# Two narrow attentions: stacked queries and keys in another row order, fetched as nine transfers for each side

## The chip, the cores and the metric

One Trainium2 chip. The program runs on all 8 of its cores at once; four cores share one batch element and compute most of the layers in full, each for itself. The time is that of the slowest core, in device microseconds. TensorE (PE) multiplies matrices, VectorE (DVE) and ScalarE (ACT) work on elements, GpSimd (POOL) helps out, SyncE (SP) issues nearly all transfers.

## The reference

A decoder of four layers, each with a self attention, a cross attention and a feed-forward part, 512 tokens of 128 features. The change touches the self attentions of layers 1 and 2. Both have 16 heads of 8 features; the second adds a learned bias that depends on the distance between query and key, clipped at 64:

```python
# layer 1
q, k, v = (split_heads(x @ w) for w in (w_Q, w_K, w_V))      # 16 heads of 8
scores = jnp.einsum('bhtd,bhsd->bhts', q, k) / jnp.sqrt(8)
attn = jnp.einsum('bhts,bhsd->bhtd', softmax(scores), v)
# layer 2
qh = qh / math.sqrt(8)
scores = jnp.einsum('bhid,bhjd->bhij', qh, kh)
rel = jnp.clip(pos[None, :] - pos[:, None], -64, 64) + 64
bias_r = jnp.einsum('bhid,rd->bhir', qh, rel_pe)
bias = jnp.take_along_axis(bias_r, rel, axis=-1)
out = jnp.einsum('bhij,bhjd->bhid', softmax(scores + bias), vh)
```

## The kernel before

The kernel keeps the activations as 128 features by 512 tokens in SBUF. Each layer is a row of *stages*. A stage (Core.stage, L138) is one block of instruction streams, one for each engine, and all engines meet at its end (line 145 in the profile). A fetch (Core.fetch, L162) issues nothing by itself: it appends its transfers to a list, and the next stage that is opened puts the whole list at the head of SP's stream (line 151), each transfer with a semaphore increment of 16 of its own. Who needs the data waits for that semaphore.

A head has 8 features, and a float32 product of q and k is made from bfloat16 parts. split_rows (L1343) splits qT and kT into three parts each, whose sum is the float32 value, and stores the parts in DRAM, ordered part, feature, head, token. stack_heads (L1376) then has a stack of 72 rows for each side: nine pairs of a query part i and a key part j, times 8 features. One matmul over the 72 rows gives all nine products of the parts at once. Before the change row 24i + 8j + d of the stack holds feature d of query part i, and in the keys' stack of key part j. fetch_heads (L1391) brings a range of heads of one side from DRAM into the stack: the queries with three transfers, each replicating one part three times over 24 rows, the keys with one transfer that replicates all three parts three times over 72 rows.

l1_attn (L1630 and on) asks for heads 0 to 3 of both sides, opens place_values' stage (L1423: a clear by POOL, small copies by DVE), asks for heads 4 to 15 and runs narrow_attention (L1446). There a step is one head and one block of 128 queries: a score matmul (L1516), a maximum (L1589), an exponential (L1563), four transposes (L1525), a copy (L1490), and once in a while the product with the values (L1531). Sixteen steps make a quad of four heads. The argument arrived says ahead of which quad TensorE waits for which fetch. The scores of three steps run ahead.

l2_attn (L2289 and on) asks for all 16 heads of the queries, then splits the relative table rel (72 rows: the 8 features repeated nine times) in a stage, then builds rel_stack from it in another, with a mask keypart that picks for each row of the stack the part that the row needs. Then it asks for the keys and opens a long stage: 64 bias matmuls of queries and rel_stack (L2349), copies of their results into rows by ACT and DVE (L2360, L2370), 32 stores of rows to DRAM by SP (L2395), and reads of the first windows, which pick the bias at the right distance (L2384). The last such read closes SP's stream. The buffer rows holds two blocks of 128 queries; the third waits until the first is stored. narrow_attention follows and waits for the keys.

Of the kernel before, what the change touches and what calls it, by code (L numbers as in the profile page):

```python
# [18 lines left out]
P = 128  # L19
# [17 lines left out]
H16, D8 = 16, 8  # L37
PAIRS = 9
# [7 lines left out]
REL = 64  # L46
# [3 lines left out]
EXT = 384  # L50


def shape_constants(share):

    p = np.arange(P)
    c = {}
# [2 lines left out]
    c["centre"] = np.eye(P) - 1.0 / P  # L59
    c["head64"] = (p[:, None] // D64 == p[None, :] // D64) * 1.0  # L60
    c["headmask"] = (p[:, None] // D8 == np.arange(H16)[None, :]) * D8 ** -0.5
    c["keypart"] = (p[:PAIRS * D8, None] // D8 % 3 == np.arange(3)[None, :]) * 1.0
    c["pick2"] = (p[:, None] // D64 == np.arange(2)[None, :]) * 1.0
    c["modulo32"] = (p[:96, None] % 32 == np.arange(32)[None, :]) * 1.0

# [21 lines left out]
    i, j = p[:, None] % WIN, np.arange(LOOK)[None, :]  # L87
    band = (j >= i) & (j <= i + WIN)
    c["band"] = np.stack([np.where(band & ((j >= WIN) | (p[:, None] >= WIN)), 0, -BIG), np.where(band, 0, -BIG)], 1)
    i = p[:, None]  # L90
# [558 lines left out]
def by_block(outT, W, srcT, func=None, scale=1.0, bias=None, n=N):  # L649

    m = W.shape[1]
    return [plain(outT[0:m, a:min(a + BLK, n)], [(W[:], srcT[0:W.shape[0], a:min(a + BLK, n)])], func, scale, bias)
            for a in range(0, n, BLK)]
# [722 lines left out]
def stack_heads(core, mem, qT, kT):  # L1376

    nc = core.nc  # L1380
    core.count += 1
    sides = list(zip(("queries", "keys"), (qT, kT)))
    stacks = [core.buffer(mem, [PAIRS * D8, H16, a.shape[-1]], n, BF16) for n, a in sides]
    layer = core.count
    tag = lambda side, first: f"{sides[side][0]}{first}_{layer}"
    with ExitStack() as inner:
        parts = [core.buffer(inner, [P, 3, a.shape[-1]], "parts", BF16) for _, a in sides]
        spread = [nc.dram_tensor(f"{n}_parts_{layer}", (3, D8, H16, a.shape[-1]), BF16, kind="Internal").ap() for n, a in sides]
        split_rows(core, P, [(parts[0], qT), (parts[1], kT)], [[spread[side][i].rearrange("d h n -> h d n") for i in range(3)] for side in range(2)])

    def fetch_heads(side, first, last):  # L1391
        stack, part = stacks[side][:, first:last, :].rearrange("c h n -> c (h n)"), spread[side][:, :, first:last, :].rearrange("i d h n -> i d (h n)")
        if side:
            pairs = [(stack, part.rearrange("i d m -> (i d) m").unsqueeze(0).broadcast_to([3, 3 * D8, part.shape[-1]]))]
        else:
            pairs = [(stack[3 * D8 * i:3 * D8 * i + 3 * D8], part[i:i + 1].broadcast_to([3, D8, part.shape[-1]])) for i in range(3)]
        core.fetch(tag(side, first), pairs)

    return stacks, fetch_heads, lambda side, first: core.fetched[tag(side, first)]


QUAD = 4
# [227 lines left out]
def l1_attn(core):  # L1630

    with ExitStack() as mem:
        sb = lambda shape, name="work": core.buffer(mem, shape, name)
        W = core.weights("l1a", mem, l1_attn_weights)
        core.need("l1a")
        qT, kT, v, o = sb([P, N], "qT"), sb([P, N], "kT"), sb([P, TILES, P], "v"), sb([P, TILES, P], "o")
        products(core, by_block(qT, W["w_Q"], core.xT, None, D8 ** -0.5) + by_block(kT, W["w_K"], core.xT)
                 + [plain(v[:, t, :], [(core.xT[:, P * t:P * t + P], W["w_V"])]) for t in range(TILES)])
        (q, k), fetch_heads, arrived = stack_heads(core, mem, qT, kT)
        for side in range(2):  # L1640
            fetch_heads(side, 0, QUAD)
        values = place_values(core, mem, v)
        for side in range(2):
            fetch_heads(side, QUAD, H16)
        narrow_attention(core, 1, S, SELF_KEYS, lambda h, t: (q[:, h, P * t:P * t + P], k[:, h, :]), values, o,
                         act_copies=2,
                         arrived={0: [arrived(side, 0) for side in range(2)], 1: [arrived(side, QUAD) for side in range(2)]})
        turn_tokens(core, qT, o)
        normalise(core, core.xT, [(core.const["centre"], core.xT), (core.const["centre"], qT)], XBLOCKS)

# [638 lines left out]
def l2_attn(core):  # L2289
# [5 lines left out]
    with ExitStack() as mem:  # L2295
# [13 lines left out]
        values = sb([P, TILES, H16, SLOT], "values")  # L2309
        (q, k), fetch_heads, arrived = stack_heads(core, mem, qT, kT)  # L2310
        fetch_heads(0, 0, H16)

        rel_parts, rel_stack = sb([PAIRS * D8, 3, EXT], "rel_parts", BF16), sb([PAIRS * D8, EXT], "rel_stack", BF16)
        split_rows(core, PAIRS * D8, [(rel_parts, rel)])
# [12 lines left out]
            return (window[:, quad % 2, :, t, :], bass.AP(scratch, t * P * H16 * EXT + quad * QUAD * EXT + P - 1, [[H16 * EXT - 1, P], [EXT, QUAD], [1, WINDOW]]))  # L2327

        first_window = [nc.alloc_semaphore(f"first_window_{t}") for t in range(TILES)]
        fetch_heads(1, 0, H16)  # L2330
        with ExitStack() as inner:
            rows = core.buffer(inner, [P, 2, H16, EXT], "rows")
            with core.stage("bias_done", "out_by_act", "out_by_dve", "stored_even", "stored_odd", "edges_kept", "cleared", "ones_set", "values_placed") as \
# [66 lines left out]
        def parts(h, t):  # L2400
# [5 lines left out]
            if b < S:  # L2406
# [5 lines left out]
                         arrived={0: [arrived(1, 0)]})  # L2412
# [488 lines left out]
def layouts(inputs):  # L2901

    a = {n: np.asarray(v) for n, v in inputs.items()}
    i = {}
# [37 lines left out]
    A = lambda n: a["L2_attn_" + n]  # L2942
    i["L2_attn_W"], i["L2_attn_Wo"] = A("in_proj_weight").T, A("out_w").T
    bias = A("in_proj_bias").reshape(3, P)
    i["L2_attn_vec"], i["L2_attn_bv"] = np.stack([bias[0], bias[1], A("out_b")], 1), bias[2]
    i["L2_attn_rel"] = np.tile(A("rel_pe")[np.clip(np.arange(EXT) - (P - 1), 0, 2 * REL)].T, (PAIRS, 1))
    i["L2_ffn_W"] = a["L2_ffn_W_experts"].transpose(2, 0, 1)
    i["L2_ffn_router"], i["L2_ffn_b_router"], i["L2_ffn_b_experts"] = a["L2_ffn_W_router"].T, a["L2_ffn_b_router"], a["L2_ffn_b_experts"]
    i["L3_attn_w_qkv"], i["L3_attn_w_gates"], i["L3_attn_w_out"] = a["L3_attn_w_qkv"], a["L3_attn_w_gates"], chunks(a["L3_attn_w_out"])
# [12 lines left out]
    i = {n: np.ascontiguousarray(v) for n, v in i.items()}  # L2962
# [30 lines left out]
```

## Time and profile before

| | us |
|---|---|
| median of 3 runs | 1490.94 |
| lowest, highest | 1489.86, 1490.95 |
| profiled execution | 1484.13 |
| its span, core 1 (slowest) | 1482.3 |
| spans of the 8 cores | 1458.1 to 1482.3 |
| granted TensorE clock, core 1 | 0.833 |

The profiled execution is one run of the program, recorded by the hardware profiler; its span runs from the first to the last instruction of a core. Busy times of an engine are what its instructions took. A wait names the engine or the transfer whose signal came last. Issues of transfers on SP have the time that SP took for the issue; the transfer itself runs on up to 16 DMA engines. The granted clock is the share of TensorE's full speed that the chip allowed.

### The profile page before, as it was taken

To read this page: it belongs to the slowest core of one execution; us is meant where nothing else is said; L and a number is where in the kernel's file an instruction comes from. 1 tells how busy PE (TensorE), PEld (TensorE's weight loads), DVE (VectorE), ACT (ScalarE), POOL (GpSimd) and SP (SyncE) were. 2 spreads that over 40 slices of the span, in tenths; PEclk is the share of its full clock that TensorE was granted. 3 is DMA by queue.
4 is the path that set the end of the run, shared out by engine and by line. 5 is a ranking of instruction groups with operands and counts; after the bars stand their busy time and mean duration, and the time that the engine had idled before them with its cause. 6 is when DMAs were issued, how large, how long until landed. Compare 5 with 4: busy or idle time off the path is not lost. (4 is left out here: it accounts for less than half of the span.)

```text
span 1482.3 us, 30682 instructions; the slowest of 8 cores (1458.1 to 1482.3 us)
## 1 busy us (share of the span) xinstructions
PE 1156.1 (78%) x11732; PEld 812.6 (55%) x11732; DVE 819.6 (55%) x1944; ACT 733.9 (50%) x1426; POOL 285.6 (19%) x220
## 2 busy tenths in 40 slices
PE   4797789994797957888899988997353878769774
PEld 2695565663454634666666666666222446527653
DVE  4442244553683436777778777883244974335342
ACT  3211341112684724776777767774233876515332
POOL 1220000000000035454555545550000000010000
PEclk8685597886697978999999999997655998869875
DMA  2000009001100013525353444331177304000000
GB/s 59 11 1 1 1 25 295 3 1 34 52 1 1 1 65 97 150 74 162 88 151 99 111 122 113 80 88 30 47 194 214 115 1 141 35 1 1 1 0 3
DMA packets 58834, 98.87 MB, mean 67 GB/s; under 512 B 9303, under 2 KB 35665, under 8 KB 57377
## 3 DMA queue, kind: packets, MB, share of 16 engines
q1 hardware_dynamic: 57457, 96.40, 22.7%
q8 instruction: 95, 1.56, 0.5%
q10 hardware_dynamic: 1232, 0.50, 0.2%
q14 instruction: 50, 0.41, 0.1%
HBM read 73.09 MB, written 23.79 MB: 65 GB/s over the span
## 5 line engine op out<-in xcount | busy, mean ns | idle before, releaser
L1525 PE MATMUL ps<-work,prob 128*128 128x128 f32 (+1 forms) x768 | 125.7, 291 | 16.6 <-ACT prob L1563 8.3
L1525 PEld LDWEIGHTS ps<-work,prob 128*128 128x128 f32 (+1 forms) x768 | 99.6, 153 | 58.2 <-ACT prob L1563 35.5
L2245 POOL TENSOR_TENSOR rows<-rows,sined 128x1024 f32<-128x1024 f32 x48 | 113.1, 2357 | 85.7 <-DVE sined L2143 85.7
L210 ACT ACT_TABLE_LOAD x80 | 102.6, 1283 | 31.4 <-PEq L145 30.1
L1872 PE MATMUL ps<-Wqkv,shifted 128*128 128x512 f32 x192 | 98.2, 636 | 23.5 <-DVE sined L2143 19.2
L1589 DVE TENSOR_REDUCE top<-ps 128x1 f32<-128x512 f32 (+1 forms) x128 | 72.8, 581 | 63.5 <-PE ps L1516 63.5
L1436 POOL MEMSET values<- 77x1024 f32 (+1 forms) x3 | 3.7, 1233 | 499.1 <-PEq L145 499.1
L1563 ACT ACTIVATE prob<-ps,top 128x154 f32<-128x154 f32 (+1 forms) x192 | 83.8, 495 | 21.8 <-DVE top L1589 21.4
L2240 POOL TENSOR_TENSOR rows<-rows,lengths 128x1024 f32<-128x1024 f32 x48 | 91.1, 1901 | 13.7 <-DVE lengths L2117 12.1
L1516 PE MATMUL ps<-keys,queries 72*128 72x512 bf16 x128 | 54.3, 434 | 44.5 <-DMA keys<-keys_parts 26.1
L1490 ACT COPY turned<-ps 128x512 f32<-128x512 f32 (+1 forms) x128 | 73.8, 578 | 23.1 <-PE ps L1525 22.7
L2141 DVE TENSOR_TENSOR rows<-ps,table 128x1024 f32<-128x1024 f32 x48 | 58.8, 1224 | 34.3 <-ACT square L2033 34.3
L1280 ACT ACTIVATE gated<-ps 128x512 f32<-128x512 f32 x36 | 21.5, 598 | 93.2 <-PE ps L1237 93.2
L2033 ACT ACTIVATE square<-ps 128x1024 f32<-128x1024 f32 x48 | 48.8, 1016 | 36.7 <-PE ps L1872 36.6
L1872 PEld LDWEIGHTS ps<-Wqkv,shifted 128*128 128x128 f32 x192 | 33.9, 197 | 53.7 <-issue 28.0
L1940 PE MATMUL ps<-turned,by_window 64*64 64x32 f32 x3072 | 51.9, 221 | 14.2 <-issue 7.7
L2170 DVE TENSOR_REDUCE top<-ps 128x16 f32<-128x1024 f32 x24 | 29.4, 1224 | 58.3 <-PE ps L1917 58.3
L1940 PEld LDWEIGHTS ps<-turned,by_window 64*64 64x64 f32 x3072 | 48.6, 136 | 20.4 <-ACT turned L2066 11.7
L2148 DVE TENSOR_REDUCE lengths<-square 128x16 f32<-128x1024 f32 x48 | 58.0, 1208 | 0.0
L1900 PE MATMUL ps<-work,rows 128*128 128x128 f32 x384 | 54.5, 276 | 3.3 <-ACT queries L2052 2.1
L1293 DVE TENSOR_TENSOR hidden<-ps,gated 128x512 f32<-128x512 f32 x36 | 24.9, 691 | 57.7 <-ACT gated L1280 57.7
L1880 PE MATMUL ps<-Wqkv,shifted 128*128 128x512 f32 x96 | 51.1, 657 | 7.1 <-DVE sined L2143 7.1
(540 smaller groups left out, 2685.6 us busy)
## 6 DMA issues: line engine op xcount, KB each, us to landing
by_window<-values_of_tokens SPq DMA_DIRECT2D x48, 512.0 KB, 6.2
values_of_tokens<-values SPq DMA_DIRECT2D x24, 512.0 KB, 4.2
Wqkv<-in_L_ffn_Wqkv SPq DMA_DIRECT2D x6, 1536.0 KB, 10.1
relative<-rows SPq DMA_DIRECT2D x32, 288.0 KB, 4.9
window<-relative SPq DMA_DIRECT2D x16, 512.0 KB, 7.1
Wo<-in_L_ffn_Wo SPq DMA_DIRECT2D x6, 512.0 KB, 7.5
gate<-in_L_ffn_gate SPq DMA_DIRECT2D x9, 256.0 KB, 7.6
up<-in_L_ffn_up SPq DMA_DIRECT2D x9, 256.0 KB, 7.9
```

Of the source, the lines that this page charges most:

```text
L210: self.nc.scalar.activation(self.spare[:, self.tables - 1:self.tables], self.const["cols"][:, 0:1], func)
L1490: copy(turned[:, quad % 2, h % QUAD:h % QUAD + G, :, P * t:P * t + P], turned_at(i)).then_inc(done, 1)
L1525: mm = nc.tensor.transpose(turned_at(i)[:, g, k, :], prob[:, i % PR, g, a:a + m], core.const["ident"])
L1563: ins = nc.scalar.activation(prob[:, i % PR, g, :], src[:, g, :], ACT.Exp, bias=top[:, i % PR, g:g + 1])
L1589: nc.vector.reduce_max(best, score(i), AX, negate=True).then_inc(max_found, 1)
L1872: mm = nc.tensor.matmul(core.bank(half), xs[:, depth(s) % 2, WIN + P * tile(s):WIN + P * tile(s) + P], Wqkv[:, depth(s) % 2, first:first + ...
L1900: mm = nc.tensor.transpose(core.bank(bank)[:, P * c:P * c + P], rows[:, (2 * u + side) % 4, P * (4 * part + c):P * (4 * part + c) + P], co ...
L1940: mm = nc.tensor.matmul(core.bank(6 + odd)[D64 * low:D64 * low + D64, P * i + WIN * j:P * i + WIN * j + WIN], by_window[half, u % 2, j, D6 ...
L2141: nc.vector.tensor_tensor(out, a, tab(0, 0, D64), ALU.mult)
L2148: nc.vector.reduce_sum(lengths[:, s % 2, kind, :], by_head(square[:, kind, :]), AX).then_inc(summed, 1)
L2240: nc.gpsimd.tensor_tensor(a, a, per_head(lengths[:, u % 2, kind, :]), ALU.mult).then_inc(scaled, 1)
L2245: nc.gpsimd.tensor_tensor(a, a, sined[:, kind, :], ALU.add).then_inc(added, 1)
```

## The change

The stack's rows change order: row 9d + 3i + j now holds feature d of query part i and key part j. One pair (i, j) then lies on 8 rows that are 9 partitions apart. fetch_heads issues one transfer for each of the nine pairs and each side, from the 8 rows of one part in DRAM. keypart and the repeated rel table follow the new order.

l1_attn asks for three ranges of heads, 0 to 3, 4 to 7 and 8 to 15, both sides of each, and all of them before place_values; narrow_attention waits ahead of the quads 0, 1 and 2 for their range. l2_attn asks for the keys right behind the queries, ahead of the stage that splits rel, and no longer ahead of the bias stage.

```diff
--- before.py
+++ after.py
@@ -59,7 +59,7 @@
     c["centre"] = np.eye(P) - 1.0 / P
     c["head64"] = (p[:, None] // D64 == p[None, :] // D64) * 1.0
     c["headmask"] = (p[:, None] // D8 == np.arange(H16)[None, :]) * D8 ** -0.5
-    c["keypart"] = (p[:PAIRS * D8, None] // D8 % 3 == np.arange(3)[None, :]) * 1.0
+    c["keypart"] = (p[:PAIRS * D8, None] % 3 == np.arange(3)[None, :]) * 1.0
     c["pick2"] = (p[:, None] // D64 == np.arange(2)[None, :]) * 1.0
     c["modulo32"] = (p[:96, None] % 32 == np.arange(32)[None, :]) * 1.0
 
@@ -1390,10 +1390,7 @@
 
     def fetch_heads(side, first, last):
         stack, part = stacks[side][:, first:last, :].rearrange("c h n -> c (h n)"), spread[side][:, :, first:last, :].rearrange("i d h n -> i d (h n)")
-        if side:
-            pairs = [(stack, part.rearrange("i d m -> (i d) m").unsqueeze(0).broadcast_to([3, 3 * D8, part.shape[-1]]))]
-        else:
-            pairs = [(stack[3 * D8 * i:3 * D8 * i + 3 * D8], part[i:i + 1].broadcast_to([3, D8, part.shape[-1]])) for i in range(3)]
+        pairs = [(stack[3 * i + j::PAIRS], part[j if side else i]) for i in range(3) for j in range(3)]
         core.fetch(tag(side, first), pairs)
 
     return stacks, fetch_heads, lambda side, first: core.fetched[tag(side, first)]
@@ -1637,14 +1634,14 @@
         products(core, by_block(qT, W["w_Q"], core.xT, None, D8 ** -0.5) + by_block(kT, W["w_K"], core.xT)
                  + [plain(v[:, t, :], [(core.xT[:, P * t:P * t + P], W["w_V"])]) for t in range(TILES)])
         (q, k), fetch_heads, arrived = stack_heads(core, mem, qT, kT)
-        for side in range(2):
-            fetch_heads(side, 0, QUAD)
+        groups = [(0, QUAD), (QUAD, 2 * QUAD), (2 * QUAD, H16)]
+        for first, last in groups:
+            for side in range(2):
+                fetch_heads(side, first, last)
         values = place_values(core, mem, v)
-        for side in range(2):
-            fetch_heads(side, QUAD, H16)
         narrow_attention(core, 1, S, SELF_KEYS, lambda h, t: (q[:, h, P * t:P * t + P], k[:, h, :]), values, o,
                          act_copies=2,
-                         arrived={0: [arrived(side, 0) for side in range(2)], 1: [arrived(side, QUAD) for side in range(2)]})
+                         arrived={first // QUAD: [arrived(side, first) for side in range(2)] for first, _ in groups})
         turn_tokens(core, qT, o)
         normalise(core, core.xT, [(core.const["centre"], core.xT), (core.const["centre"], qT)], XBLOCKS)
 
@@ -2309,6 +2306,7 @@
         values = sb([P, TILES, H16, SLOT], "values")
         (q, k), fetch_heads, arrived = stack_heads(core, mem, qT, kT)
         fetch_heads(0, 0, H16)
+        fetch_heads(1, 0, H16)
 
         rel_parts, rel_stack = sb([PAIRS * D8, 3, EXT], "rel_parts", BF16), sb([PAIRS * D8, EXT], "rel_stack", BF16)
         split_rows(core, PAIRS * D8, [(rel_parts, rel)])
@@ -2327,7 +2325,6 @@
             return (window[:, quad % 2, :, t, :], bass.AP(scratch, t * P * H16 * EXT + quad * QUAD * EXT + P - 1, [[H16 * EXT - 1, P], [EXT, QUAD], [1, WINDOW]]))
 
         first_window = [nc.alloc_semaphore(f"first_window_{t}") for t in range(TILES)]
-        fetch_heads(1, 0, H16)
         with ExitStack() as inner:
             rows = core.buffer(inner, [P, 2, H16, EXT], "rows")
             with core.stage("bias_done", "out_by_act", "out_by_dve", "stored_even", "stored_odd", "edges_kept", "cleared", "ones_set", "values_placed") as \
@@ -2943,7 +2940,7 @@
     i["L2_attn_W"], i["L2_attn_Wo"] = A("in_proj_weight").T, A("out_w").T
     bias = A("in_proj_bias").reshape(3, P)
     i["L2_attn_vec"], i["L2_attn_bv"] = np.stack([bias[0], bias[1], A("out_b")], 1), bias[2]
-    i["L2_attn_rel"] = np.tile(A("rel_pe")[np.clip(np.arange(EXT) - (P - 1), 0, 2 * REL)].T, (PAIRS, 1))
+    i["L2_attn_rel"] = np.repeat(A("rel_pe")[np.clip(np.arange(EXT) - (P - 1), 0, 2 * REL)].T, PAIRS, 0)
     i["L2_ffn_W"] = a["L2_ffn_W_experts"].transpose(2, 0, 1)
     i["L2_ffn_router"], i["L2_ffn_b_router"], i["L2_ffn_b_experts"] = a["L2_ffn_W_router"].T, a["L2_ffn_b_router"], a["L2_ffn_b_experts"]
     i["L3_attn_w_qkv"], i["L3_attn_w_gates"], i["L3_attn_w_out"] = a["L3_attn_w_qkv"], a["L3_attn_w_gates"], chunks(a["L3_attn_w_out"])
```

## Rows read from the trace of the kernel before

**Rows 1.** Head of the page of the slowest core

```profile
span 1482.3 us, 30682 instructions; the slowest of 8 cores (1458.1 to 1482.3 us)
```

**Rows 2.** Waits, 350 to 480 us: engine line waited for, total us, times, longest

```profile
PE ps L1516 <- DMA keys<-keys_parts: 26.1, 2, 18.9
```

**Rows 3.** Waits, 1056 to 1135 us

```profile
PE ps L2349 <- DMA queries<-queries_parts: 26.0, 1, 26.0
```

**Rows 4.** Timeline of SP, 358 to 372 us: start us, us, issue, count

```profile
361.43 2.35 SPq L151 DMA_DIRECT2D queries<-queries_parts  x3
363.82 0.69 SPq L151 DMA_DIRECT2D keys<-keys_parts  x1
365.19 2.13 SPq L151 DMA_DIRECT2D queries<-queries_parts  x3
```

**Rows 5.** Timeline, 350 to 460 us: start us, us, instruction [idle before, releaser]

```profile
365.21 1.28 ACT L1563 ACT_TABLE_LOAD   x1 [7.79 <-PEq L145]
...
373.06 1.87 PE L1516 MATMUL ps<-keys,queries 72*128 72x512 bf16 x4 [18.94 <-DMA keys<-keys_parts]
...
380.85 0.44 PE L1516 MATMUL ps<-keys,queries 72*128 72x512 bf16 x1
...
386.91 0.44 PE L1516 MATMUL ps<-keys,queries 72*128 72x512 bf16 x1
...
395.04 0.59 PE L1516 MATMUL ps<-keys,queries 72*128 72x512 bf16 x1 [7.17 <-DMA keys<-keys_parts]
...
401.10 0.38 PE L1516 MATMUL ps<-keys,queries 72*128 72x512 bf16 x1
```

**Rows 6.** DMA view, 365 to 396 us: packets; queue with its share of 16 engines

```profile
DMA packets 282, 2.26 MB, mean 73 GB/s; under 512 B 21, under 2 KB 21, under 8 KB 137
...
q1 hardware_dynamic: 281, 2.24, 17.8%
```

**Rows 7.** Timeline, 1045 to 1130 us

```profile
1060.94 2.32 SPq L151 DMA_DIRECT2D queries<-queries_parts  x3
...
1063.98 0.32 DVE L2320 TENSOR_SCALAR rel_stack<-rel_parts,keypart 72x384 bf16<-72x384 bf16 x1 [0.79 <-PEq L145]
...
1066.14 0.69 SPq L151 DMA_DIRECT2D keys<-keys_parts  x1
...
1078.62 12.98 PE L2349 MATMUL ps<-rel_stack,queries 72*128 72x384 bf16 x40 [26.02 <-DMA queries<-queries_parts]
```

**Rows 8.** Table by stretch: busy us of engines (count), TensorE clock, DMA share, GB/s

```profile
1088.80:1092.40 3.60, 2.80 (x9) 1.06 (x7) 0.95 (x3) 0.44 (x1) 0.00 (x0) 0.50 0.53 150
1092.40:1126.00 33.60, 8.04 (x24) 3.26 (x24) 9.27 (x34) 6.62 (x16) 0.00 (x0) 0.50 0.93 242
```

**Rows 9.** Timeline of SP, 1129 to 1130 us

```profile
1129.44 0.36 SPq L2384 DMA_DIRECT2D window<-relative  x1
```

**Rows 10.** Timeline, 1126 to 1136 us

```profile
1130.24 1.28 ACT L1563 ACT_TABLE_LOAD   x1 [18.19 <-PEq L145]
```

**Rows 11.** Timeline of SP, 1235.4 to 1239 us: C has 16 rows, Wout 64

```profile
1237.35 0.43 SPq L151 DMA_DIRECT2D C<-in_L_ffn_C  x1
1237.83 0.41 SPq L151 DMA_DIRECT2D Win<-in_L_ffn_Win  x1
1238.29 0.56 SPq L151 DMA_DIRECT2D Wout<-in_L_ffn_Wout  x1
```

**Rows 12.** Timeline of SP on core 0, 1247.6 to 1249 us: b_experts has 8 rows

```profile
1248.24 0.35 SPq L151 DMA_DIRECT2D experts<-in_L_ffn_b_experts  x1
```

**Rows 13.** Table by stretch, 395 to 420 us, columns as in group 8

```profile
395.00:401.10 6.10, 6.06 (x25) 4.92 (x26) 4.28 (x7) 3.27 (x6) 0.00 (x0) 0.53 0.00 0
401.10:420.00 18.90, 18.19 (x133) 10.19 (x131) 16.66 (x28) 16.26 (x28) 0.00 (x0) 1.00 0.00 1
```

**Rows 14.** DMA view, 1078 to 1094 us

```profile
DMA packets 1481, 2.71 MB, mean 169 GB/s; under 512 B 82, under 2 KB 1409, under 8 KB 1409
```

**Rows 15.** DMA view, 1094 to 1126 us

```profile
DMA packets 7230, 7.81 MB, mean 244 GB/s; under 512 B 404, under 2 KB 7229, under 8 KB 7229
```

## The prediction

> **What bounds the kernel now.** The page's head gives the profiled execution a span of 1482.3 us on core 1 [rows 1]. No engine is busy all the way, so I read the two stages that the diff touches, in the order waits, then timelines, then transfers.
>
> In the list of waits for the first attention (l1_attn) TensorE waits for the keys' fetch twice, 26.1 us together, 18.9 us the longer [rows 2]. In the second one (l2_attn) its wait for the queries' fetch is 26.0 us [rows 3]. The sync queue's timeline shows the other side [rows 4]: in place_values' stage three query issues start at 361.43 and one key issue at 363.82; after it, from 365.19, the same four for heads 4 to 15. The timeline [rows 5] then has the first score at 373.06, after 18.94 us without work, and the score that opens the second quad at 395.04, after 7.17 us. So heads 0 to 3 land late, and heads 4 to 15 later than the first quad lasts.
>
> Why so slow: from 365 to 396 us the hardware queue filled 17.8% of 16 engines, that is 2.85 of them, at a mean of 73 GB/s [rows 6]. Three engines work, about 25.6 GB/s each. Three is also the outer count of the replicated source, in both old forms.
>
> In l2_attn [rows 7] the query issues start at 1060.94, rel_stack is made from 1063.98, the key issue follows at 1066.14, and the bias matmuls start at 1078.62, when the queries are there. The keys still move then: at 25.6 GB/s a 16 KB row takes 0.64 us, and 24 rows on each of three engines 15 us, so until about 1094. The stores of the bias rows share their queue. The table by stretch shows what comes of it [rows 8]: for 3.6 us from 1088.8 the DMA engines are 53% busy, then 93%. The phase ends with the sync queue's last window issue at 1129.44, which lasts 0.36 us [rows 9]; ScalarE starts the next stage at 1130.24 after 18.19 us of waiting at the block's line [rows 10]. Nothing else was left to do, so a stage ends only when SP has issued everything in it. That decides what the change costs.
>
> **The change part by part.** New constants, the row order of rel and keypart's columns cost nothing: sizes and instruction counts of the matmuls and of rel_stack stay.
>
> *How many issues.* fetch_heads now gives nine transfers for each side and range of heads. In l1_attn three ranges and two sides make 54, where 8 stood. Nothing opens a stage between the calls, so all 54 are put at the head of place_values' stage, and TensorE can't enter narrow_attention before SP is through. In l2_attn 18 issues stand at the head of the stage that splits rel, where 3 stood, and the key issue of the stage after next is gone.
>
> *What one issue costs.* The trace has no transfer to rows 9 partitions apart. The nearest by form are plain two-dimensional ones in a quiet queue: 16 rows 0.43 us, starts 0.48 us apart [rows 11]; 8 rows, on core 0, 0.35 us [rows 12], which with the gap of 0.04 makes 0.39. A dearer one: 64 rows 0.56 us [rows 11], with the gap 0.60. The dearest are the replicated fetches themselves, three in 2.35 us and one of 0.69 [rows 4], 0.73 with the gap. A new transfer is no longer replicated and has the same two dimensions on both sides, so I take 0.47, nearest to the plain rows, and keep 0.39 and 0.73 as ends. The sum below hangs on this: with p for the price it is 72p - 39.3 us, which changes sign at 0.55.
>
> *l1_attn.* SP is through at 361.43 + 54 x 0.47 = 386.8. From SP's last issue to the next stage's first one it took 0.7 us (364.51 to 365.19 [rows 4]), so scores start at 387.5 instead of 373.06: +14.5. The table load that ScalarE does at 365.21 for 1.28 us [rows 5] loses its cover, but the first score and its maximum take as long. By then all 36 transfers of heads 0 to 7 have been issued for some 9 us; the wait of 7.17 us goes: -7.2. With it goes a second slow start: the granted clock was 0.53 from 395.0 to 401.1 and 1.00 after [rows 13]. Five score steps, from 395.04 to 401.10 (four between them), took 1.21 us each; seven before the wait, from 380.85 to 386.91 (six between), 0.87 [rows 5]: 5 x 0.34 = -1.7. Sum +5.6 us. What is late next is nothing in the transfers; if the bytes of one range took over 14 us they would be.
>
> *l2_attn.* SP is through at 1060.94 + 18 x 0.47 = 1069.4, the next stage starts at 1070.1, and rel_stack's stage takes the 2.2 us from 1063.98 to 1066.14 [rows 7]. The bias matmuls start at 1072.3 instead of 1078.62: -6.3. The queries must be there: nine transfers of 128 KB in 11 us need 105 GB/s, or four engines at 25.6 GB/s; more than three are needed for this step, and I expect eight, one for each row. No engine but SP works on the path in this stretch. The POOL clear of values and the key wait at narrow_attention's start stay off the path.
>
> *The stores.* With the keys gone before they start, the dip at 1088.8 goes. The store packets are those under 2 KB: 1409 until 1094 [rows 14], against 7229 in the 32 us after, 226 per us [rows 15]. At that pace 1409 need 6.2 us; they took 12 from the phase's start at 1082. I leave 1 us (an estimate) for the first issue's way through the queue: -4.8. Ends: the dip alone, 3.6 us x (0.93 - 0.53)/0.93 = 1.5; and 4.8 + 7% of 33.6 us = 7.2, if the later stretch fills up too [rows 8]. l2_attn gains 11.1 us.
>
> *Sum.* +5.6 - 11.1 = -5.5 us on the profiled execution, which took 1484.13 us with 1482.3 of span: 1478.6. The median of the three runs is 6.8 above that execution, and I carry the difference over: 1490.94 - 5.5 = 1485.4.
>
> **The rivals.** *The dearer issue.* At 0.60 the sum is 72 x 0.60 - 39.3 = +3.9, 1494.8 us. For it: 64 rows; against it: 16 and 8 rows at 0.43 or less.
>
> *The dearest issue, slower than before.* What makes an issue of the old fetches 0.68 to 0.69 may be that three of 16 engines are used, not the replication; then nine transfers pay it each. With the gap 0.725: 72 x 0.725 - 39.3 = +12.9, 1503.8 us. It is the queue of SP behind the block's end that turns the shorter transfers into a loss, from 0.55 us on. Against it: core 0's 8 rows at 0.35 [rows 12]. The Trainium skill, DMA: Bandwidth & Descriptors, in the section on why a DMA increments its semaphore by 16, says that the issuing sequencer itself writes the part of the count for which no engine posts. That would be such a price for every transfer on fewer than 16 engines; the 8 rows at 0.35 speak against it.
>
> *The stores are bound by their own bytes.* At 93% busy the lost 4.8 us may be caught up anyway: -0.7, 1490.2 us. Against it: 93% is near the ceiling, and little can be caught up there.
>
> *One engine.* If a strided destination lands on one engine, 72 query rows of 0.64 us take 46 us and the bias starts at 1107: +28 in l2_attn. In l1_attn the second range, 288 rows of 0.16 us after 361.4, is 5 us late and the third 32 more: with the 5.6 about +43. Sum about +71, 1562 us. For it: only that the form is new. The same section of the skill gives the engine count as the largest number up to 16 that divides the slowest dimension of both sides, which is 3 for the old fetches, as rows 6 have it, and 8 for the new ones; by that rule this rival falls.
>
> *The block's end doesn't wait for SP.* Then the first scores start when heads 0 to 3 land, some 2 us after the 18th issue, at 372: -10 in l1_attn, -21 in all, 1470 us. Against it: rows 9 and 10.
>
> **How the numbers follow.** The forecast, an issue between 0.39 and 0.50 us, has 0.50; its own range is 72 x 0.39 - 39.3 = -11.2 to -3.3, 1480 to 1488. The issue at 0.60 has 0.15, at 0.725 0.15, stores that don't gain 0.12, one engine 0.04, no wait for SP 0.04. A measurement of this kernel can tell about 0.2%, 3.0 us. Faster: 0.44 of the forecast, 0.02 of the stores' case, 0.04 of the last: 0.50. Same: 0.06 of the forecast, 0.10 of the stores', 0.04 of the issue at 0.60: 0.20. Slower: 0.11 + 0.15 + 0.04 = 0.30. The range runs from the cheapest issue, 1480, to the dearest, 1504, and leaves out the two last cases and what lies beyond the ends.
>
> **What would show it.** Starts of the fetch issues 0.47 us apart; the first l1_attn score at 387.5, right behind SP's last issue, and no wait before the second quad; the bias matmuls 11.4 us after the first query issue; no dip in the stores. Wrong it is if an issue costs over 0.55 us, or if TensorE still waits for a fetch.

## The result, and the profile after

The changed kernel takes 1500.61 us (median of 20 runs) where the kernel before, timed with it, takes 1490.71: a ratio of 1.0054, 95% interval 1.0038 to 1.0069. It is slower by about 8 us (0.0054 x 1490.7). The medians are of all runs, the ratio leaves out those in which half of the chip's cores ran slower at a lower granted clock. Forecast were 1485.4 us and a gain, so the direction was wrong. The profiled execution took 1500.48 us.

The head of the page of the changed kernel; its slowest core is now core 0, and the rows below are of that core. Line numbers are lower by 3 than before [rows 1]:

```profile
span 1498.7 us, 30719 instructions; the slowest of 8 cores (1471.2 to 1498.7 us)
```

Waits of the changed kernel, 355 to 490 us (engine line waited for: us in total, times, longest us) [rows 2]:

```profile
PE ps L1513 <- PEq L145: 43.8, 1, 43.8
ACT L1560 <- PEq L145: 40.3, 1, 40.3
```

TensorE no longer waits for a transfer in l1_attn. Its 43.8 us are spent at L145, where a block ends. SP's timeline, 350 to 430 us, shows what the block waits for [rows 4]:

```profile
362.98 5.94 SPq L151 DMA_DIRECT2D queries<-queries_parts  x9
368.96 5.76 SPq L151 DMA_DIRECT2D keys<-keys_parts  x9
374.77 6.18 SPq L151 DMA_DIRECT2D queries<-queries_parts  x9
380.99 5.76 SPq L151 DMA_DIRECT2D keys<-keys_parts  x9
386.80 5.76 SPq L151 DMA_DIRECT2D queries<-queries_parts  x9
392.60 5.76 SPq L151 DMA_DIRECT2D keys<-keys_parts  x9
```

And the timeline, 396 to 404 us [rows 5]:

```profile
399.18 1.28 ACT L1560 ACT_TABLE_LOAD   x1 [40.29 <-PEq L145]
...
399.37 1.86 PE L1513 MATMUL ps<-keys,queries 72*128 72x512 bf16 x4 [43.76 <-PEq L145]
```

SP issues from 362.98 to 398.36 us, and the first score follows 1.0 us later. Nine issues take 5.76 us in four of the six groups, and by the starts at 380.99 and 386.80 they are 5.81/9 = 0.645 us apart, with the gap of 0.04 between two issues. Two groups took longer (5.94 and 6.18 us), so over all 54 the mean is 35.42/54 = 0.656. The forecast took 0.47.

SP's timeline of l2_attn, 1060 to 1170 us [rows 7, 9]:

```profile
1085.00 5.92 SPq L151 DMA_DIRECT2D queries<-queries_parts  x9
1090.96 5.77 SPq L151 DMA_DIRECT2D keys<-keys_parts  x9
1103.32 28.45 SPq L2392 DMA_DIRECT2D relative<-rows  x24
...
1142.85 3.90 SPq L2381 DMA_DIRECT2D window<-relative  x3
```

The timeline, 1096 to 1104 us [rows 7]:

```profile
1097.71 0.32 DVE L2318 TENSOR_SCALAR rel_stack<-rel_parts,keypart 72x384 bf16<-72x384 bf16 x1 [10.46 <-PEq L145]
...
1099.91 4.32 PE L2346 MATMUL ps<-rel_stack,queries 72*128 72x384 bf16 x13 [23.39 <-PEq L145]
```

The bias matmuls wait for the block's end too (PEq L145), no longer for the queries. They start 14.9 us after the first query issue, against 17.7 before. The table by stretch (columns as in [rows 8]) shows the stores, and the start of l1_attn [rows 13]:

```profile
1103.30:1110.00 6.70, 6.70 (x22) 3.09 (x21) 5.92 (x12) 4.94 (x11) 0.00 (x0) 0.50 0.82 185
1110.00:1113.60 3.60, 2.87 (x9) 1.03 (x7) 1.01 (x3) 0.48 (x1) 0.00 (x0) 0.50 0.92 263
1113.60:1145.80 32.20, 8.04 (x24) 3.31 (x24) 9.27 (x34) 6.61 (x16) 0.00 (x0) 0.50 0.94 242
399.00:406.50 7.50, 6.91 (x24) 4.57 (x25) 5.21 (x9) 6.34 (x10) 0.00 (x0) 0.51 0.03 9
406.50:470.00 63.50, 58.85 (x425) 33.86 (x423) 54.26 (x88) 53.22 (x90) 0.00 (x0) 1.00 0.01 1
```

The dip to 0.53 at the start of the stores is gone: 0.92 stands in its place. In l1_attn there is one stretch near half of the full clock, 0.51, instead of two: in the kernel before, the first scores, from 373 to 381 us, ran at 0.53, and those from 395.0 to 401.1 at 0.53 again [rows 13].

The DMA view of the changed kernel, 1084.9 to 1103 us, from the first query issue to the first store [rows 6]:

```profile
DMA packets 289, 2.37 MB, mean 131 GB/s; under 512 B 144, under 2 KB 144, under 8 KB 144
...
q1 hardware_dynamic: 288, 2.36, 36.3%
```

Eighteen transfers left 144 packets of data, rows of 16 KB, and 144 short ones, 8 for each transfer; I read these as the engines' signals that they are done, so 8 engines for each transfer, where 3 worked before. The Trainium skill, DMA: Bandwidth & Descriptors, in the section on why a DMA increments its semaphore by 16, gives the largest number up to 16 that divides the slowest dimension of both sides, 8 here; the trace agrees.

So that stages can be compared, here is the mean over the eight cores of five times, worked out from the starts in each trace. *Start*: first l1_attn fetch issue to first score. *Attention*: first score to the attention's end. *Bias*: first l2_attn query issue to first bias matmul. *To store*: from there to the first store issue. *Stores*: from there to the last window issue.

| kernel | start | attention | bias | to store | stores | sum against before | ratio, 95% |
|---|---|---|---|---|---|---|---|
| before | 11.4 | 80.7 | 17.5 | 3.4 | 47.4 | | |
| after | 36.4 | 71.6 | 14.8 | 3.4 | 42.3 | +8.2 | 1.0054 [1.0038, 1.0069] |
| split | 13.4 | 71.7 | 14.8 | 3.4 | 42.2 | -14.9 | 0.9914 [0.9886, 0.9943] |
| l2only | 11.3 | 80.2 | 14.8 | 3.4 | 42.0 | -8.7 | 0.9940 [0.9906, 0.9975] |
| late | 36.4 | 71.7 | 9.7 | 5.5 | 42.3 | +5.1 | 1.0045 [1.0015, 1.0075] |
| adjacent | 22.8 | 71.6 | 20.3 | 3.4 | 47.2 | +5.0 | 1.0025 [1.0005, 1.0045] |
| adjacent_split | 8.9 | 72.2 | 20.4 | 3.4 | 47.6 | -7.8 | 0.9932 [0.9910, 0.9954] |
| triple_split | 7.0 | 72.1 | 11.2 | 3.4 | 42.6 | -24.1 | 0.9821 [0.9803, 0.9838] |
| triple_split_late | 6.9 | 72.1 | 11.2 | 3.4 | 41.9 | -25.0 | 0.9893 [0.9845, 0.9940] |
| spread_split_late | 6.9 | 72.1 | 9.1 | 3.4 | 42.1 | -26.8 | 0.9812 [0.9757, 0.9867] |

For the changed kernel the stages give +24.9 - 9.0 - 2.6 - 5.1 = +8.2 us, which accounts for the whole loss.

### The profile page after: what moved, and what is told of

The parts are those of the page before. It is cut to its first block and busy times, and to the rows that moved or that the text cites. A ratio compares the mean times of both kernels' runs of the same rounds, so it can differ in the third digit from the quotient of the medians.

```text
span 1498.7 us, 30719 instructions; the slowest of 8 cores (1471.2 to 1498.7 us)
## 1 busy us (share of the span) xinstructions
PE 1160.5 (77%) x11708; PEld 815.9 (54%) x11732; DVE 819.4 (55%) x1944; ACT 733.5 (49%) x1426; POOL 285.5 (19%) x220
## 5 line engine op out<-in xcount | busy, mean ns | idle before, releaser
L1522 PE MATMUL ps<-work,prob 128*128 128x128 f32 (+1 forms) x768 | 121.3, 284 | 17.5 <-ACT prob L1560 9.3
L1522 PEld LDWEIGHTS ps<-work,prob 128*128 128x128 f32 (+1 forms) x768 | 95.1, 148 | 58.5 <-ACT prob L1560 38.4
L1487 ACT COPY turned<-ps 128x512 f32<-128x512 f32 (+1 forms) x128 | 73.7, 577 | 20.4 <-PE ps L1522 19.7
L1513 PEld LDWEIGHTS ps<-keys,queries 72*128 72x128 bf16 x128 | 13.1, 104 | 83.8 <-issue 68.7
```

The source lines that it names most:

```text
L1487: copy(turned[:, quad % 2, h % QUAD:h % QUAD + G, :, P * t:P * t + P], turned_at(i)).then_inc(done, 1)
L1513: mm = nc.tensor.matmul(score(i), lhsT, rhs, start=not mask, stop=True)
L1522: mm = nc.tensor.transpose(turned_at(i)[:, g, k, :], prob[:, i % PR, g, a:a + m], core.const["ident"])
```

## The experiments

**What an issue costs, by form.** The kernel before, with a stage ahead of the output in which SP issues fourteen forms of transfer, six of each, and waits after each six. Only the issues are read, not the time of the whole.

```diff
+                    forms = [
+                        lambda i: (fa[0:128, at(i)], r(128, i)),
+                        lambda i: (fa[0:8, at(i)], r(8, i)),
+                        lambda i: (fa[0:72:9, at(i)], r(8, i)),
+                        lambda i: (fa[0:16, at(i)], r(16, i)),
+                        lambda i: (fa[0:112:7, at(i)], r(16, i)),
...
+                    for form in forms:
+                        for i in range(6):
+                            sp.dma_start(*form(i)).then_inc(got, 16)
+                            count += 16
+                        sp.wait_ge(got, count)
```

> The kernel before, with one more stage ahead of the output: SP issues fourteen forms of transfer, six of each, in a quiet queue, from a DRAM tensor to a spare tile; the output is the same. It measures the disputed price of an issue. Theory A (the number of rows decides through the number of engines: what is not spread over all 16 costs more): 128, 64 and 16 rows cost 0.43 us each in a row of their kind, whatever their stride, and 8, 4, 1, 24 and 72 rows 0.60 or more, also where they lie side by side. Rival B (the stride of 9 partitions): 8 rows side by side 0.43, 8 rows 9 apart 0.60, 16 rows 7 apart dear as well. Rival C (the length of a row): 8 rows of 512 bytes 0.43 or less, 8 rows of 2 KB 0.60. The replicated forms of 24 rows tell what replication adds: 0.68 for the outer count of 3, as in the trace of before, and either the same for an outer count of 8, or 0.60.

SP's timeline on core 1, one late issue of the six for 8 rows side by side, 8 rows 9 apart, 16 side by side, 16 rows 7 apart:

```profile
1488.22 0.42 SPq L2924 DMA_DIRECT2D form_a<-form_src  x1
...
1493.44 0.60 SPq L2924 DMA_DIRECT2D form_a<-form_src  x1
...
1497.64 0.42 SPq L2924 DMA_DIRECT2D form_a<-form_src  x1
...
1502.51 0.57 SPq L2924 DMA_DIRECT2D form_a<-form_src  x1
```

For plain transfers the step between the destination's rows makes the price. Eight engines or sixteen, 128 rows or 8, 512 bytes or 2 KB in a row: 0.42 to 0.43 us on this core each time, as long as the rows lie side by side. Exceptions are 64 rows side by side, 0.58 us, which stay unexplained, and 4 rows and 1 row, 0.33 and 0.34. Eight rows 9 apart take 0.60, and 0.60 on all cores. A replicated source is dear without any step: 24 rows side by side take 0.68 with the outer count 3 and 0.65 with 8, 48 rows with the outer count 16 take 0.58. So the rival of the dearest issue fell with its reason, the number of engines, though its price was nearer than mine.

**Which steps are dear.** The same with sixteen forms, two of them from the run before.

```diff
+                    forms = [lambda i, n=n, lo=lo, st=st: (fa[lo:lo + n * st - st + 1:st, at(i)], r(n, i)) for n, lo, st in (
+                        (8, 0, 1), (8, 0, 2), (8, 0, 4), (8, 0, 8), (8, 0, 9), (8, 0, 16), (8, 8, 1), (8, 60, 1), (4, 0, 9), (12, 0, 1), (12, 0, 9),
+                        (32, 0, 1), (48, 0, 1), (96, 0, 1), (32, 0, 3))]
+                    forms.append(lambda i: (fa[0:72:9, 128 * i:128 * i + 128], form_src[0:8, 0:128]))
```

> The kernel before with a stage of measured issues ahead of the output, six of each form, in a quiet queue. What in a stride costs: 8 rows of 2 KB at partition strides 1, 2, 4, 8, 9 and 16; 8 rows side by side from partitions 0, 8 and 60; 4 rows 9 apart; 12 rows at strides 1 and 9; 32, 48 and 96 rows side by side, 32 rows 3 apart; 8 rows of 512 bytes 9 apart. Theory (any stride over 1 costs the same, whatever the rows and bytes): 0.60 at every stride over 1 on 8 rows, 0.42 (odd cores) or 0.29 (even) at stride 1 from any partition. Rival (only strides that are no power of two are dear): 0.42 at 2, 4, 8 and 16.

SP's timeline on core 1, 8 rows at steps 1, 2 and 8:

```profile
1492.28 0.42 SPq L2912 DMA_DIRECT2D form_a<-form_src  x1
...
1497.52 0.60 SPq L2912 DMA_DIRECT2D form_a<-form_src  x1
...
1508.13 0.58 SPq L2912 DMA_DIRECT2D form_a<-form_src  x1
```

Every step above 1 that was tried is dear, 0.54 to 0.70 us over all cores. Eight rows that start at partition 8 or 60 cost the same 0.42; 32, 48 and 96 rows side by side too. The number of rows still counts a little: 4 rows 9 apart cost 0.56, 12 rows 0.70, and 32 rows 3 apart 0.57. Why a step makes SP slower stays open.

**Only the block's end taken away (split).** The first range is fetched ahead of place_values, the other two behind it; each fetch keeps its form.

```diff
-        for first, last in groups:
-            for side in range(2):
-                fetch_heads(side, first, last)
+        for side in range(2):
+            fetch_heads(side, 0, QUAD)
         values = place_values(core, mem, v)
+        for first, last in groups[1:]:
+            for side in range(2):
+                fetch_heads(side, first, last)
```

> The changed kernel, with one edit: the fetches of heads 4 to 7 and 8 to 15 are asked for behind place_values, so that only 18 of the 54 issues stand in the stage that TensorE waits for. Theory (a stage ends only when SP has issued everything in it, and the transfers themselves are fast enough): the first score 18 x 0.645 + 1.2 = 12.8 us after the first issue instead of 36.4, no wait ahead of quads 1 and 2 (36 further issues take 23.2 us, the second range is issued 11.6 us into the quad of 14.8 us), l1_attn's attention 71.7 us as in the changed kernel; 15.4 us faster than before, ratio 0.990. Rival (the long pause or the nine transfers themselves cost the time): the first score moves, but the waits for heads 4 to 7 come back, attention 75 us or more, gain under 12 us.

It is 0.9914 of before. The list of waits of split, 355 to 490 us:

```profile
PE ps L1513 <- DMA keys<-keys_parts: 20.7, 1, 20.7
```

One wait for the first keys, and none for a later range, although 36 issues now run beside the first quad. The start falls from 36.4 to 13.4 us and no other stage moves by more than 0.1. The 36 issues, at 0.645 us each 23.2 us, made the loss: they stood between SP and the end of a block that TensorE had to pass.

**Only the l2_attn part (l2only).** l1_attn fetches in the old form and place, in the new row order.

```diff
+        if not old:
             pairs = [(stack[3 * i + j::PAIRS], part[j if side else i]) for i in range(3) for j in range(3)]
+        elif side:
+            pairs = [(stack, part.rearrange("i d m -> (i d) m").unsqueeze(0).broadcast_to([3, 3 * D8, part.shape[-1]]))]
+        else:
+            pairs = [(stack[3 * D8 * i:3 * D8 * i + 3 * D8], part[i:i + 1].broadcast_to([3, D8, part.shape[-1]])) for i in range(3)]
...
-        (q, k), fetch_heads, arrived = stack_heads(core, mem, qT, kT)
...
+        (q, k), fetch_heads, arrived = stack_heads(core, mem, qT, kT, old=True)
...
```

> l2_attn as in the changed kernel, l1_attn with the fetches of the kernel before (three and one replicated transfers, heads 0 to 3 ahead of place_values, the rest behind it); row orders differ between the two layers. Theory (the whole loss is SP's 54 issues at 0.645 us in place_values' stage): the first bias matmul 14.8 us after the first query issue (before 17.5), the store phase 42.3 us (before 47.4), so 7.7 us faster than before, ratio 0.995; l1_attn as before, first score 11.4 us after the first issue and both waits there. Rival (the l2_attn part gains nothing by itself, the stores are bound by their bytes): store phase 47 us, 2.6 us faster, ratio 0.998.

0.9940: the l2_attn part alone gains, and l1_attn's two waits stand as before (start 11.3, attention 80.2).

**Only the keys of l2_attn asked for late.** Is it their early issue that empties the stores' queue, or the eight engines?

```diff
         fetch_heads(0, 0, H16)
-        fetch_heads(1, 0, H16)
...
         first_window = [nc.alloc_semaphore(f"first_window_{t}") for t in range(TILES)]
+        fetch_heads(1, 0, H16)
```

> The changed kernel, but the keys of l2_attn are asked for where the kernel before asks for them, ahead of the bias stage. Tells whether the stores gain because the keys are gone before they start, or because the keys now run on more engines. Theory (more engines: nine transfers in 5.8 us leave no tail): bias matmuls 8.8 us after the first query issue (changed kernel 14.8), first store 2.4 us later after the first bias matmul, store phase 42 to 43 us; against the changed kernel 3.6 us faster, against before 4.6 us slower, ratio 1.003. Rival (only the early issue helps): store phase 45 us or more, no better than the changed kernel.

1.0045. The stores take 42.3 us as in the changed kernel, so the gain doesn't need the early issue. It doesn't need a free queue at the first store either. In the traces the last row of the keys lands 3.9 us after the first store issue here (mean of the eight cores), in the kernel before 11.3 us after it, in the changed kernel 2.5 us ahead of it. So a tail of 4 us cost nothing that shows, and one of 11 us goes with 5 us more. The nine key issues leave the way to the bias (9.7 us) and come between bias and first store instead (5.5 us for 3.4).

**Rows side by side (adjacent, adjacent_split).** If the step is what costs, row 8(3i + j) + d, with nine transfers of 8 adjacent rows, makes the issues cheap and keeps the eight engines. Alone, and with the split from above. (keypart and the repeated rel table follow the rows, here and in the kernels below.)

```diff
-        pairs = [(stack[3 * i + j::PAIRS], part[j if side else i]) for i in range(3) for j in range(3)]
+        pairs = [(stack[D8 * (3 * i + j):D8 * (3 * i + j) + D8], part[j if side else i]) for i in range(3) for j in range(3)]
```

> The changed kernel with the row order of the kernel before: the nine transfers of a side go to 8 rows side by side each; their number, bytes, engines and places are as in the changed kernel. Theory (the stride of 9 partitions makes an issue dear: in the run of the forms 8 rows side by side took 0.42 us on cores 1, 3, 5, 7 and 0.29 on the others, 8 rows 9 apart 0.60 on all): on the odd cores issues 0.46 us apart, first score of l1_attn 26.5 us after the first issue (changed kernel 36.4), first bias matmul 11.3 us after the first query issue (14.8); 13 us faster than the changed kernel there, 5 us faster than before, ratio 0.997, or down to 0.991 where the even cores with 0.34 us decide. Rival (the long source rows of 4 to 16 KB make it dear): issues 0.645 us apart as before, ratio 1.005.

> Rows side by side as in the run before, and the fetches of heads 4 to 15 asked for behind place_values as in split. Theory (both terms add up): first score 9.6 us after the first issue on the odd cores, no wait ahead of quads 1 and 2 (attention 71.7 us), bias after 11.3 us, store phase 42 us; 22 us faster than before, ratio 0.985. Rival (the issues now outrun the eight engines and the bytes bind): the waits ahead of the second or third quad come back, attention over 73 us.

Half of it missed: 1.0025 where 0.997 was expected, and 0.9932 with the split where 0.985 was. SP's timeline of adjacent on its slowest core, core 3, in l1_attn and in l2_attn:

```profile
383.36 4.12 SPq L151 DMA_DIRECT2D keys<-keys_parts  x9
...
1073.53 3.98 SPq L151 DMA_DIRECT2D queries<-queries_parts  x9
1077.56 4.12 SPq L151 DMA_DIRECT2D keys<-keys_parts  x9
```

The issues do cost 0.46 us (4.12 for nine) on this core, and l1_attn's start comes down to 22.8 us, the mean of 25.9 on odd cores, where 26.5 was expected, and 19.6 on even ones. But in l2_attn the bias comes even later than before the change (20.3 us for 17.5), the stores are back at their old time, and the timeline has the old wait:

```profile
1094.95 12.98 PE L2346 MATMUL ps<-rel_stack,queries 72*128 72x384 bf16 x40 [29.77 <-DMA queries<-queries_parts]
```

The DMA view of adjacent, 1073.5 to 1098 us, from the first query issue to just before the first store:

```profile
DMA packets 185, 1.58 MB, mean 65 GB/s; under 512 B 88, under 2 KB 88, under 8 KB 88
...
q1 hardware_dynamic: 184, 1.57, 49.5%
```

96 packets of data took 0.495 x 16 x 24.5 us of engine time, 2.0 us each; in the changed kernel 144 took 0.363 x 16 x 18.1, 0.73 us each. (The short packets' time is in both.) Engines as many, bytes as many, and each row nearly three times slower: where the rows land matters. My theory had no place for that. It also lengthens the stores: the last row of the keys lands 11.3 us after the first store issue, as in the kernel before. With the split no wait for a later range comes back (attention 72.2 us).

**Where rows land (ports).** The kernel before with a stage of its own again: six transfers of 8 rows of 16 KB for each step between rows.

```diff
+                    for st in (1, 9, 2, 4, 8, 16, 3):
+                        for i in range(6):
+                            sp.dma_start(fa[0:7 * st + 1:st, 4096 * i:4096 * i + 4096], form_src[0:8]).then_inc(got, 16)
+                            count += 16
+                        sp.wait_ge(got, count)
```

> The kernel before with a stage ahead of the output that moves, for each of the partition strides 1, 9, 2, 4, 8, 16 and 3, six transfers of 8 rows of 16 KB from DRAM into a spare tile, and waits for them. It asks why the transfers of the run with rows side by side were slow, though as many engines had them. Theory (the 8 rows enter SBUF by few ports when they lie side by side; the Trainium skill, SBUF — State Buffer, the section on the DMA port swizzle, puts partitions 0 to 3 on one port, 4 to 7 on the next, and partitions 32 apart on the same): six transfers need about 4 us at strides 9 and 4 (eight ports), twice that at 2, 8 and 16 (four ports), four times that, about 15 us, at stride 1 (two ports), in between at 3. Rival (the eight engines are slowed by reading neighbouring rows in DRAM, or by issues in quick succession): the same time at all strides over 1, as the source and the issue price are the same there.

The DMA view on core 1, first for step 1 (1510.1 to 1526.2 us), then for step 9 (1526.3 to 1533.4 us):

```profile
DMA packets 96, 0.79 MB, mean 49 GB/s; under 512 B 48, under 2 KB 48, under 8 KB 48
...
q1 hardware_dynamic: 96, 0.79, 41.7%
...
DMA packets 96, 0.79 MB, mean 111 GB/s; under 512 B 48, under 2 KB 48, under 8 KB 48
...
q1 hardware_dynamic: 96, 0.79, 32.1%
```

Both on eight engines (48 short packets for six transfers). 48 rows took 0.417 x 16 x 16.1/48 = 2.2 us each side by side, and 0.76 us each 9 apart. From the first packet to the last, six transfers took about 14 us at step 1, 7.5 at 2, 8 and 16, 7.3 at 3, and on all cores 5.2 to 6.1 at 4 and 9; for these two 4 us were expected. The times differ among the steps above 1, too, so the rival falls. The Trainium skill, SBUF — State Buffer, in the section on the DMA port swizzle, puts four neighbouring partitions on one port, the partition 32 further on the same one and the one 64 further on another. By that, step 1 has four rows on a port, steps 2, 8 and 16 have two, step 3 at most two, steps 4 and 9 one. The measured times stand in that order; that the ports are the reason is inferred from it.

**Fewer, larger transfers (triple_split).** Both prices at once: three transfers of 24 adjacent rows for each side instead of nine of 8, row 24i + 3d + j, the outer count of the replicated source 8, and the split.

```diff
-        pairs = [(stack[3 * i + j::PAIRS], part[j if side else i]) for i in range(3) for j in range(3)]
+        pairs = [(stack[3 * D8 * i:3 * D8 * i + 3 * D8], part.rearrange("i d m -> d i m") if side else part[i].unsqueeze(1).broadcast_to([D8, 3, part.shape[-1]])) for i in range(3)]
```

> Another row order, 24i + 3d + j: a side is three transfers of 24 rows side by side, each replicated inside (the queries) or gathered from three parts (the keys), so that the outer count is 8 and not 3; heads 4 to 15 asked for behind place_values. Theory (few issues and eight engines are what counts): an issue 0.65 us as the replicated form with outer count 8 in the run of the forms, six of them 4.1 us; first score 6 us after the first issue, attention 71.7 us, bias 8 us after the first query issue (the rows of 16 KB bind now: nine for each engine and side), store phase 43 us; 28 us faster than before, ratio 0.981. Rival (replication inside keeps three engines, or reading a row three times in a row is slow): first score 10 us or more, waits ahead of quad 1 come back, ratio over 0.99.

0.9821, as expected. SP's timeline on its slowest core, the second range of l1_attn:

```profile
367.35 2.03 SPq L151 DMA_DIRECT2D queries<-queries_parts  x3
369.42 2.01 SPq L151 DMA_DIRECT2D keys<-keys_parts  x3
```

An issue costs 0.69 us with its gap ((2.03 + 0.04)/3), more than the 0.645 of the changed kernel, but there are a third as many: a side takes 2.0 us instead of 5.8. What stays short of its expectation is the bias, 11.2 us for 8, and by 1 us the first score, 7.0 for 6. In the stores nothing is lost (42.6 us), though the last row of the keys lands 3.9 us after the first store issue.

**Is it the keys that hold back the queries? (triple_split_late, spread_split_late).** The first has the keys of l2_attn asked for late, too. The second does that too, and spreads each transfer's 24 rows 3 apart, row 9d + 3j + i; this line is what it changes further.

```diff
-        pairs = [(stack[3 * D8 * i:3 * D8 * i + 3 * D8], part.rearrange("i d m -> d i m") if side else part[i].unsqueeze(1).broadcast_to([D8, 3, part.shape[-1]])) for i in range(3)]
+        pairs = [(stack[i::3], part.rearrange("i d m -> d i m") if side else part[i].unsqueeze(1).broadcast_to([D8, 3, part.shape[-1]])) for i in range(3)]
```

> triple_split, with the keys of l2_attn asked for ahead of the bias stage, so that the queries have the engines alone. Theory (the bias matmuls wait for the queries' bytes there, which share the way with the keys): bias after 9.5 us instead of 11.2, store phase at most 1 us longer as the keys now move into its start; ratio to before 0.981. Rival (the keys in the store phase cost what the bias gains): store phase 44.5 us or more, ratio 0.983 or over.

> As triple_split_late, but row 9d + 3j + i: each of the three transfers of a side goes to 24 rows 3 apart, so that an engine's rows lie far from the others'. Theory (the stride makes an issue some 0.2 us dearer, 0.85 to 0.9 us, but three issues for a side bear that, and packets are back at 0.61 us from 0.9): first score 7 us after the first issue, attention 71.7 us, bias after 8 us, store phase 42.5 us, 28 to 29 us faster than before, ratio 0.981 or a little under. Rival (few issues matter more than the spread): bias after 9.5 us as in triple_split_late, first score later than 7.5 us, ratio 0.983.

Late keys alone leave the bias at 11.2 us, where 9.5 was expected: it isn't the keys. (Its ratio of 0.9893 has a wide interval. By its stages it is triple_split; their sum of -25.0 us would make 0.983, just outside the interval, and what takes the rest stays open.) With the rows spread as well the bias comes to 9.1 us, where 8 was expected, and the ratio is 0.9812. The first query issues of l2_attn, in triple_split and in spread_split_late:

```profile
1060.14 2.18 SPq L151 DMA_DIRECT2D queries<-queries_parts  x3
...
1050.66 2.18 SPq L151 DMA_DIRECT2D queries<-queries_parts  x3
```

Expected were 0.85 to 0.9 us for an issue to rows 3 apart. It takes what it takes with the rows side by side: in this form, dear already, the step adds nothing. triple_split and spread_split_late can't be told apart by their times; both are 1.8 to 1.9% faster than the kernel before. That spread rows help shows in the bias alone.

## Why the prediction was wrong

- *What bounds the kernel, three engines for the old fetches, a block that ends only when SP has issued everything:* right. Split shows the last one: 36 issues moved out of the block give back the whole loss and more.
- *What one issue costs, 0.47 us:* **this step failed.** An issue costs 0.645 us with its gap. The 0.47 came from plain rows side by side [rows 11], and the low end from 8 rows on core 0 [rows 12]. That 0.35 is the lowest of eight: the same issue took 0.36 to 0.81 us on the other cores of that trace, 0.66 on core 1, the core that the other rows are from. None of these rows had what is new in the change, a step between the destination's partitions. I put the new form beside them by its two dimensions and its rows; forms and strides show that these matter less and the step does. By the prediction's own sum, 72 x 0.645 - 39.3 = +7.1 us, and +7.9 with the mean of 0.656, against +8.2 in the stages.
- *l1_attn:* first score at 387.5 us, that is 26.1 after the first issue; it was 36.4. That is the price (54 x 0.175 = 9.5) and 0.8 us more, from the two slower groups of nine (0.6) and from SP's last issue to the first score (1.0 for 0.7). The wait ahead of the second quad and the second slow start went: -7.2 - 1.7 = -8.9 forecast, -9.0 measured.
- *l2_attn:* bias 11.4 us after the first query issue; it was 14.8, and 18 x 0.175 = 3.2 of the difference is the price again. The queries were there in time, on eight engines, as expected: their last row landed 9.2 us after the first issue.
- *The stores:* -4.8 us forecast, -5.1 measured. The reason given was only half right: the keys are gone before the stores start, but late and triple_split gain as much with a tail of 3.9 us. The slow stores, 47 us before and in adjacent, go with a tail of 11.3 us. So the number agrees better than its reason, and that is luck.
- *Rivals:* the dearer issue at 0.60 (1494.8 us) and the dearest at 0.725 (1503.8) stand on either side of what came. The dearest had the right mechanism, SP's queue behind the block's end, and the wrong reason. The Trainium skill, DMA: Bandwidth & Descriptors, in the section on why a DMA increments its semaphore by 16, states that the sequencer writes the part of the count for which no engine posts. The forms run shows no price for it: 8 rows on eight engines and 16 rows on sixteen (8 and 16 short packets for a transfer) both take 0.42 us on core 1, and on even cores the 8 rows are the cheaper ones, 0.295 for 0.42. Stores bound by their own bytes, one engine, and a block's end that doesn't wait for SP fell.

## What to carry to other kernels

Ask of each new transfer what in its form no row of the trace has, and let that, not what it shares with known ones, set the price and the weight of the dear end. Count the issues that stand in the block before the work that needs them; here 54 of them at 0.645 us cost more than the transfers they made faster, and moving 36 behind the next block turned +0.5% into -0.9%. With few rows in a transfer, where they land sets how fast they move, 2.2 us a row side by side and 0.76 us 9 apart in the run ports. Fewer transfers, of 24 rows instead of 8, gave the best times here; spreading their rows brought the bias forward by another 2 us, which the whole time doesn't resolve.

## What the runs showed of the hardware that was not expected

- A step between the destination's partitions makes a plain issue on SP dearer: 8 rows 0.42 us at step 1, 0.60 at 2, 4 and 9, 0.58 at 8 and 16 (core 1). For the 24-row transfers, dear already, it made no difference: three take 2.18 us, side by side or 3 apart. 64 rows side by side cost 0.58 to 0.60, while 48, 72, 96 and 128 cost 0.37 to 0.43. Why is open.
- Cores differ: 8 rows side by side cost 0.42 us on odd cores and 0.295 on even ones; 9 apart it is 0.60 on all. Open as well.
- Eight rows of 16 KB move at 2.2 us each side by side and at 0.76 us each 9 apart, on eight engines both times.
